# Values of batches 0 and 1 ahead of the first scores, and a new order of the first loads

**Profile.** The page is one execution under the profiler, slowest core; times in us unless marked ns, Lnnn a source line. Parts: engine busy times, 40 slices in busy tenths (PEclk is TensorE's granted clock), DMA queues, the critical chain, the costliest instruction groups (busy, mean ns, idle before and its releaser), DMA issues.

```text
span 104.5 us, 1739 instructions
## 1 busy us (share of the span) xinstructions
PE 96.9 (93%) x562; PEld 75.1 (72%) x564; DVE 80.6 (77%) x210; ACT 66.1 (63%) x125; POOL 43.6 (42%) x78
## 2 busy tenths in 40 slices
PE   7799999999999999999999987999999697899990
PEld 2268988988889898897878975444444386889970
DVE  0544296497998999597597979559999998879991
ACT  0421071657972755636738978789888989799800
POOL 6030335047083583508517594055696560350000
PEclk9999999999999999999999999999999999999999
DMA  2999999999354010010985500000000000005555
GB/s 51 333 371 336 376 422 419 419 407 401 138 6 44 0 45 9 23 34 0 150 154 116 110 0 0 0 6 3 0 0 0 0 0 0 0 6 192 209 201 201
DMA packets 11176, 13.54 MB, mean 130 GB/s; under 512 B 6432, under 2 KB 7712, under 8 KB 11168
## 3 DMA queue, kind: packets, MB, share of 16 engines
q1 hardware_dynamic: 10304, 12.39, 37.9%
q10 hardware_dynamic: 864, 1.05, 3.2%
HBM read 10.09 MB, written 2.10 MB: 117 GB/s over the span
## 4 chain that ended last, share of the span: by engine, by line
PE 47%; DVE 20%; DMA 16%; POOL 5%; issue 4%; ACT 3%; SPq 1%; DVEq 0%; POOLq 0%
PE ps L465 9%; DVE hmax L1100 9%; PE ps L686 9%; DMA spread<-rstd 8%; PE ps L503 5%; PE ps L485 5%; DMA r_wide<-spread 5%; DMA wk_sb<-in_wk 4%; DVE shared L1095 4%; PE ps L635 2%; POOL shared L436 2%; PE ps L523 2%; PE ps L540 2%; PE ps L691 2%; PE ps L516 2%
## 5 line engine op out<-in xcount | busy, mean ns | idle before, releaser
L635 PE MATMUL ps<-xq,wguT 128*128 128x512 bf16 x78 | 17.2, 379 | 0.7 <-DVE xq L1075 0.6
L436 POOL TENSOR_TENSOR shared<-up_sb,silu 128x1024 f32<-128x1024 f32 x5 | 11.8, 2366 | 9.5 <-ACT up_sb L830 9.5
L635 PEld LDWEIGHTS ps<-xq,wguT 128*128 128x128 bf16 x80 | 7.8, 98 | 9.8 <-issue 0.6
L465 PE MATMUL ps<-wvT,shared 128*128 128x256 f32 x56 | 13.3, 381 | 0.0
L485 PE MATMUL ps<-shared,a_sb 128*128 128x256 f32 x56 | 13.2, 379 | 0.0
L1100 DVE TENSOR_REDUCE hmax<-shared 128x1 f32<-128x2048 f32 (+1 forms) x6 | 12.7, 2109 | 0.6
L825 ACT ACTIVATE silu<-ps,gu_scale 128x1024 f32<-128x1024 f32 x10 | 11.2, 1115 | 2.1 <-PE ps L635 2.1
L503 PEld LDWEIGHTS ps<-uT,shared 128*128 128x128 f32 x64 | 10.7, 190 | 2.2 <-DVE uT L892 1.0
L503 PE MATMUL ps<-uT,shared 128*128 128x256 f32 (+1 forms) x64 | 12.0, 330 | 0.2 <-DVE uT L892 0.2
L465 PEld LDWEIGHTS ps<-wvT,shared 128*128 128x128 f32 x56 | 10.6, 190 | 1.8 <-DMA shared<-in_xc 0.4
L686 PE MATMUL ps<-hq,wdT 128*128 128x256 bf16 x80 | 10.6, 273 | 0.3 <-DVE hq L1135 0.3
(11 more groups left out here) (120 smaller groups left out, 188.4 us busy)
## 6 DMA issues: line engine op xcount, KB each, us to landing
shared<-in_xc SPq DMA_DIRECT2D x6, 512.0 KB, 10.8
out<-xn SPq DMA_DIRECT2D x7, 256.0 KB, 2.0
xs<-in_x SPq DMA_DIRECT2D x3, 512.0 KB, 8.4
shared<-in_wgu SPq DMA_DIRECT2D x3, 512.0 KB, 7.8
wd<-in_wd SPq DMA_DIRECT2D x1, 896.0 KB, 11.8
shared<-in_xc SPq DMA_DIRECT2D x3, 256.0 KB, 6.9
xs<-in_x ACTq DMA_DIRECT2D x2, 256.0 KB, 5.4
r_wide<-spread SPq DMA_DIRECT2D x4, 128.0 KB, 4.7
```

Of the source, the lines that this page charges most:

```text
L436: nc.gpsimd.tensor_tensor(hid[:, 2 * i + 1, :], up_sb[i % 2][:], silu1[i % 2][:], ALU.mult).then_inc(hid_done[1], 1)
L465: last = nc.tensor.matmul(values_bank(b, k), ctxT(b)[:, e, k * P:(k + 1) * P], weights[:, e, :], start=(e == 0), stop=(e == KT - 1))
L635: last = nc.tensor.matmul(bank(4 * half + 2 * g + c), wguT[:, i, g, k, :], xq[:, k, col:col + CH], start=(k == 0), stop=(k == KT - 1))
```

**Starting point.**

| what | before |
|---|---|
| time, median of 3 runs | 106.75 us (106.43 to 106.78) |
| time of the profiled execution | 106.31 us |
| its span | 104.5 us |
| TensorE busy (matmul) | 96.9 us, 93% |
| VectorE, ScalarE, GpSimd busy | 77%, 63%, 42% |
| TensorE's share of the chain that ended last | 47% |
| first projection A begins (after Wk's load) | 5.45 us |

**Reference program.**

```python
qh = einsum('bse,he->bsh', layernorm(x), Wq)
kh = einsum('bse,he->bsh', ctx, Wk)
vh = einsum('bse,he->bsh', ctx, Wv)
scores = where(causal, einsum('bqh,bkh->bqk', qh, kh) / 16, -inf)
x = x + tanh(g_xattn) * einsum('bqk,bkh->bqh', softmax(scores, axis=1), vh)
xq = act_fake_quant(layernorm(x))          # scale from the largest |value| of the whole tensor
h = act_fake_quant(silu(xq @ Wgate_q.T) * (xq @ Wup_q.T))
x = x + tanh(g_ffn) * (h @ Wdown_q.T)
```

**Patch.** Wv's load moves ahead of x of batch 0 on ScalarE's queue, the transposed x of batch 0 is loaded in one transfer with one semaphore, the context of batch 1 moves to ScalarE's queue, and SyncE's later loads wait for the context of batch 0 and begin with batch 2's context. TensorE computes both value tiles of batch 0 ahead of its queries and the values of batch 1 ahead of scores(0); `spread_deviation(1)` goes behind `project_queries(1)`. VectorE takes the statistics of batch 1 behind the scaling of batch 0's queries.

```diff
@@ -200,7 +200,7 @@
         wv_g_ready = sem("wv_g_ready")
         scalars_here = sem("scalars_here")
         c_here = [sem(f"c_here{b}") for b in range(2)]
-        xT0_here = [sem(f"xT0_here{e}") for e in range(KT)]
+        xT0_here = sem("xT0_here")
         xT1_here = sem("xT1_here")
         xc_here = [sem(f"xc_here{b}") for b in range(2, B)]
         x_here = [sem(f"x_here{n}") for n in range(5)]
@@ -310,12 +310,11 @@
             sp.dma_start(wq_sb[:, 0], wq_in[:, 0]).then_inc(wq_here[0], 16)
             sp.dma_start(wk_sb[:], wk_in).then_inc(wk_here, 16)
             sp.dma_start(ctxT(0), xc_in[0, :, 0]).then_inc(c_here[0], 16)
-            sp.dma_start(xT(0)[:, 0], xc_in[0, :, 1, 0]).then_inc(xT0_here[0], 16)
+            sp.dma_start(xT(0), xc_in[0, :, 1]).then_inc(xT0_here, 16)
             sp.dma_start(xT(1), xc_in[1, :, 1]).then_inc(xT1_here, 16)
-            sp.dma_start(ctxT(1), xc_in[1, :, 0]).then_inc(c_here[1], 16)
-            sp.wait_ge(wv_here, 16)
+            sp.wait_ge(c_here[0], 16)
+            load_xc(2)
             load_x(2)
-            load_xc(2)
             load_wgu(0)
             load_xc(3)
             load_wgu(1)
@@ -543,10 +542,12 @@
                         last.then_inc(a_mm, 1)
             pe.wait_ge(c_here[0], 16)
             pe.wait_ge(wv_here, 16)
-            values_tile(0, 0)
+            for k in range(QT):
+                last = values_tile(0, k)
+            last.then_inc(v_done, 1)
             for f in range(KT):
                 for e in range(KT):
-                    pe.wait_ge(xT0_here[e], 16)
+                    pe.wait_ge(xT0_here, 16)
                     pe.wait_ge(a_ready, e + 1)
                     last = nc.tensor.matmul(query_bank(0, f), a_sb[:, e, f * P:(f + 1) * P], xT(0)[:, e, :],
                                             start=(e == 0), stop=(e == KT - 1))
@@ -554,16 +555,14 @@
                 if f == 0:
                     pe.wait_ge(consts, 4)
                     spread_deviation(0)
-            values_tile(0, 1).then_inc(v_done, 1)
+            pe.wait_ge(c_here[1], 16)
+            values(1)
 
             for b in range(LAST - 1):
                 scores(b)
+                project_queries(b + 1)
                 if b == 0:
                     spread_deviation(1)
-                project_queries(b + 1)
-                if b == 0:
-                    pe.wait_ge(c_here[1], 16)
-                    values(1)
                 if b + 2 < LAST:
                     values(b + 2)
                 else:
@@ -712,9 +711,9 @@
         @block.scalar
         def _(act):
             act.dma_start(wq_sb[:, 1], wq_in[:, 1]).then_inc(wq_here[1], 16)
+            act.dma_start(wvT[:], wvT_in).then_inc(wv_here, 16)
             act.dma_start(xs[:, 0:QT, :], x[:, 0:QT, :]).then_inc(x_here[0], 16)
-            act.dma_start(wvT[:], wvT_in).then_inc(wv_here, 16)
-            act.dma_start(xT(0)[:, 1], xc_in[0, :, 1, 1]).then_inc(xT0_here[1], 16)
+            act.dma_start(ctxT(1), xc_in[1, :, 0]).then_inc(c_here[1], 16)
             act.dma_start(xs[:, QT:2 * QT, :], x[:, QT:2 * QT, :]).then_inc(x_here[1], 16)
             act.dma_start(scalars[:], scalars_in).then_inc(scalars_here, 16)
 
@@ -978,11 +977,12 @@
                     nc.vector.tensor_scalar(clip_diag[:, n, :], ident[:], clip_scale[:, n:n + 1], None,
                                             ALU.mult).then_inc(clip_diag_done, 1)
 
-            for b in range(2):
-                stats1(b)
-                variance1(b)
+            stats1(0)
+            variance1(0)
             for f in range(KT):
                 scale_queries(0, f)
+            stats1(1)
+            variance1(1)
             dve.wait_ge(consts, 3)
 
             for b in range(LAST - 1):
```

**Predicted.** TensorE was taken to bound the kernel; scaled values at 18.68 us against attend(0) at 18.30 gave a 0.38 us wait, about 0.45 with the hop back, reaching the end: 107.2 us expected, range 106.5 to 108.0.

**Effect.** Slower: a run takes 0.7% more time than it did.

| | before | after |
|---|---|---|
| median time | 106.43 us (106.14 to 106.84, 22 runs) | 107.52 us (22 runs) |
| ratio after / before | | 1.007, 95% interval 1.0045 to 1.0096 |
| profiled execution, its span | 106.31 us, 104.5 us | 106.88 us, 105.1 us |
| batch 0's values begin | 7.43 us | 7.48 us |
| attend(0) begins (timeline) | 18.14 us | 18.69 us |

The change makes the kernel slower. The times after do not form one group as those of before do: seven lie from 106.33 to 106.88 us, fourteen from 107.44 to 108.38, and one, at 147.07 us with a mean granted clock of 0.66, is a disturbance and is left out of every comparison. The lower seven have a median of 106.50 us, only 0.07 above before, and the upper fourteen one of 107.67.

What follows compares the result with a forecast made beforehand.

Steps and rivals of the forecast that it cites:

- ScalarE is held back by its own program order: Batch 0's softmax: spread_deviation(1) moves from 12.68 to near 16.14 us, and ScalarE takes deviation_out(1) ahead of exponentials(0).
- The size of the wait: Before attend(0): scaled values ready at 18.68 us against 18.30, so TensorE waits 0.38 us, with the hop back about 0.45.
- It reaches the end: After attend(0): TensorE runs without slack, so the wait of about 0.45 us lengthens the whole kernel.
- Nothing is won at the start: Start of the chain: Wk stays second in its queue with 256 KB beside it as before, so no gain.
- its way to the other side: Start: Wk or the context lands 0.8 us earlier beside contiguous Wv, outweighing the wait: 106.4 us; faster given 0.12.
- The loads should hide: Batch 0's loads: x lands near 7.2 us, its deviation is ready by about 9.3, against a need at 10.0.
- VectorE's later row maxima of batch 1: Second batch on VectorE: row maxima start about 1 us late, inside the slack before attend(1).

**Why the prediction was right on the time, and where its steps missed.**

The prediction forecast 107.2 us, 0.45 above the 106.75 first measured for the kernel before, by a wait of ScalarE's making before attend(0), batch 0's attention product. Measured were 107.52 us against 106.43, ratio 1.007 with an interval of 1.0045 to 1.0096. The main cause of the slowdown is the later place of the spread of batch 1's deviation, a product of 0.22 us on TensorE that now stands behind the values of batch 1 and the query projection: ScalarE, which runs its program in order, waits for it before batch 0's softmax, and TensorE then waits for ScalarE. With all loads as before and the new order alone, the kernel took 106.98 us, ratio 1.0056 (1.0035 to 1.0078), and TensorE waited the same 0.45 us; with the spread alone put back ahead of the query projection, the changed kernel took 106.49 (mean of ten runs 106.59, against 106.40 of the kernel before beside it), and the wait was gone. This accounts for 0.6 of the 1.1 us between the medians. The rest comes from the loads at the start and is only in part explained.

That the time came within 0.3 us is in part luck. The three first runs of the kernel before had a median 0.32 us above that of the later 22, and the forecast rise of 0.45 us is less than half of the 1.09 between the medians.

- **ScalarE is held back by its own program order: right.** The prediction put the spread near 16.14 us and the first scaled values ready at 18.68. Measured were 16.08 and 18.55. ScalarE waited 5.47 us for that product while the row maxima of batch 0 lay ready from about 15.1 us.
- **The size of the wait: too small.** The prediction had 0.38 us and 0.07 more until TensorE resumes, about 0.45. TensorE did sit idle for 0.45 us, but the first pair of products behind the wait also took 0.67 us in the chain in place of 0.43. That is 0.69 us at the wait. Ahead of it the kernel after is 0.11 us shorter (10.49 us from batch 0's values to the spread of batch 2 before, 10.38 after), and 0.58 is left: 11.72 us from values to attend(0)'s second pair against 11.14.
- **"It reaches the end": right, to 0.1 us.** From attend(0) on, the kernel took 87.74 us before and 87.68 after. Before, TensorE waited 0.23 us for the last broadcast of deviations ahead of the scores of batch 7, the last; after, when TensorE comes later, this wait is gone.
- **"Nothing is won at the start": wrong as a mechanism.** The prediction reasoned that Wk has 256 KB beside it as before, and had an earlier landing only as its way to the other side. Wk landed 3.3 to 3.7 us after its issue in the five profiles with Wv beside it, and 3.8, 4.2 and 4.6 us after it in the three with x of batch 0 beside it. That alone wins little: in the kernel before, TensorE's first product A (of Wq and Wk) ended at 7.44 us just as the context of batch 0 landed, at about 7.4, and the values need both. Where the context came earlier too, it counted: with the spread put back, one profiled execution began batch 0's values at 6.87 us instead of 7.43 and took 105.70 us. In the profiled execution of the changed kernel nothing came of it, because the products of A ran partly at the lower of TensorE's two paces (the last section has its rows) and ended no sooner.
- **"The loads should hide": wrong in part of the executions.** x's landing hid, as forecast: its statistics began at 7.39 us and TensorE did not wait for its deviation. VectorE's later row maxima of batch 1 cost nothing either, as attend(1) did not wait. The context of batch 0 did not always hide: in an execution of 107.66 us it landed 6.5 us after its issue, against 5.7 before, and TensorE waited 1.42 us for it with A finished. That moved the values from 7.43 to 8.19 us. 0.76 for this and 0.68 from the values to attend(0) give 106.31 + 1.44 = 107.75, less the 0.09 returned behind it: the 107.66 measured. What makes such a landing frequent stays open. The new order with only Wv moved ahead of x took 107.05 us, with only the other load changes 107.08, and with both 107.5 to 107.6, the second of these too close to the third to be parted from it by eight runs; the traffic falls to 168 GB/s at 5 to 6 us in the late execution, and no run shows what the DMA engines waited for there.
- **The median** of the changed kernel thus holds three terms: 0.6 to 0.7 us for the spread in both of its profiles, in some executions a gain at the start, and in others a loss there, 0.76 us in the late one that was profiled. The seven fastest of its 21 undisturbed runs have a median of 106.50 us, 0.07 above before, so they must have won about 0.5 us back; that this is the earlier start of the values is an inference from the profile at 105.70 us. The prediction had the first term at three quarters of its size and put both others at nothing.

The page "DMA: Bandwidth & Descriptors" of the Trainium skill, section "Issuing engines are not separate DMA queues", says that transfers started by different engines run on the same 16 DMA engines and interleave. The traces agree: in the late execution the context from SyncE's queue (at 8.14 us) and x from ScalarE's (at 8.5) were both late, against about 6.7 and 7.4 in the execution of 106.88 us, and Wk landed sooner with Wv than with x on the other queue. So what stands beside a load on the other queue is part of its price.

**What to carry to other kernels.**

A small product that feeds another engine is priced by what stands behind it in that engine's program, not by its own length: 0.22 us of TensorE work, moved behind 3.4 us of other work, held up a whole softmax. When large steps are moved ahead of such a product, move it ahead of them too. To a wait of TensorE add what its restart costs, here about 0.25 us whether the wait was 0.32 or 0.89 us long. For first loads look at the arrival of each in several executions: one profile of the changed kernel, at 106.88 us, had the context in time, and the next, at 107.66, had not.

**What the runs showed of the hardware.**

A wait of TensorE costs more than its length. The pair of products after 0.45 us of idle time took 0.67 us in the chain, in each of five profiles with that wait; the same pair in an unbroken row took 0.43. Of the 0.24 us between them, 0.16 is overlap: in the unbroken row a product starts while the one ahead of it is still draining (18.14 against an end at 18.30 before), and after a wait it cannot. The other 0.08 is between the starts of the two pairs, 0.51 us after the wait and 0.43 in the row. The extra does not grow with the wait: A, after 0.89 us in the kernel before, took 1.99 us in the chain where an unbroken row of eight such products takes 1.73, and with the old order and the new loads four products after 0.32 us took 1.13 in place of 0.86.

TensorE's pace at the start differs between executions of like kernels. In the kernel after, the ten warm-up products and the first of A stood like this in the chain, beside a group of the same 512 columns from later on:

```profile
0.76 4.43 PE ps L454 x10
5.18 2.46 PE ps L539 x8
...
64.72 2.55 PE ps L634 x11
```

The warm-up products, from 0.76 us on without a pause, take 0.44 us each for 512 columns, the 1.2 GHz level; the later ones 0.23, the 2.4 GHz level. The granted clock reads 1.00 in both stretches, so here only the durations show the difference; the kernel before has the same slow products in its first 4 us, though its granted clock read full throughout. A took 2.46 us in this execution and 1.99 before, where the last warm-up product already had the shorter duration. That is why Wk's early landing brought nothing in this profile. The Trainium skill's page "TensorE: Matmul & The Clock Gate", section "Part 1: The HAM clock gate (the "warmup" mystery)", says that the moment at which the pace of TensorE rises varies from run to run; the profiles agree: A ran at full pace throughout in the second profile of the same kernel (1.89 us in the timeline against 2.67).
